# Local-attention stage of a small transformer: the order of TensorE's work within a step, and where the row sums, the cosine product, the sine product and the rotations stand

## The chip, the cores and the metric

The kernel runs on one core of a Trainium2 chip. The metric is the device time of one execution in microseconds (us). Before the change it is 4144.27 us, the median of three runs (4140.55 to 4147.69). The engines are called by their names: TensorE (PE in the rows; PEld is its weight load), VectorE (DVE), ScalarE (ACT), GpSimd (POOL) and SyncE (SP), which issues the transfers. Each engine works off its own instructions in order; the engines meet only at semaphores.

## The reference

The input is 8 sequences of 512 tokens with 128 features. A first stage is one pre-normalised attention with 16 heads; it is not touched. The second stage has 6 layers, each a local attention and a feed-forward part, each with a residual. What the change touches is the front half of the local attention:

```python
for i in range(DEPTH):                                   # 6
    x = attn_layer(shift_tokens(x), Wqkv[i], ...) + x
    x = ffn_layer(shift_tokens(x), ln_g[i], ...) + x
...
q, k, v = jnp.split(x @ Wqkv, 3, -1)                     # 16 heads of 64
q = l2norm(q) * qs                                       # k alike
q = q * cos * scale + rotate_half(q) * sin * scale       # k with 1 / scale
...
sim = jnp.einsum('bhwie,bhwje->bhwij', bq, bk2) * QK_SCALE   # windows of 32, keys of this and the last window
sim = jnp.where(mask, -big, sim)
out = jnp.einsum('bhwij,bhwje->bhwie', jax.nn.softmax(sim, -1), bv2)
return out_of_all_heads @ Wo
...
hg = layernorm(x) * g + bln ... ;  x = a * gelu(gate) @ W2 + b2
```

Everything is f32. The projections are done as three products of rounded parts (high by high, high by rest, rest by high).

## The kernel before, in words

Stage two is written with explicit semaphores and one instruction list for each engine (`build_stage2`). A layer goes through its 8 sequences, and a sequence through 8 steps `p`: a step projects queries and keys of one group of four heads for one half of the tokens (a unit), so a layer has 64 units. The work of a unit is spread over six steps, by fixed lags: in step n TensorE projects unit n, sums the squares of unit n-1 (`LAG_MIX` 1), scores unit n-3 (`LAG_SCORE` 3), transposes the probabilities of unit n-4 and multiplies them with the values (`LAG_VALUE` 4), and applies the output weights to unit n-5 (`LAG_WO` 5). After the 64 full steps of a layer come six short ones that drain the pipeline, then the feed-forward part; layer after layer the same.

The order within a step is the order in which `step` is written for each engine. TensorE before: rounded mask (L1188, adds the window's mask to the score banks), scores (L1198), transposes (L1178), projection (L1221 to L1223, twelve matmuls), values (L1233 to L1235), output weights (L1246 to L1249), probabilities by values (L1269), sums of squares (L1287). The projection of one unit lies in one PSUM tile, `s2_proj`, that is not doubled. ScalarE squares it (L946), VectorE multiplies it with the cosines (L1102) and then with the sines (L1107), and the next projection waits for both products. GpSimd adds the two halves of the squares (L837) and, once both products are there, combines them (the two rotations, L814); TensorE sums over each head (L1287); ScalarE makes the inverse norm out of it (L967, L973); VectorE multiplies (L792) and so writes `s2_qk`, which the scores read. The sums' bank `s2_bank` 0 is shared with the layer norm of the sequence before: in step 5 (`WO_STEP`, also called `LN_STEP`) its output is complete and fetched; in step 6 TensorE takes the mean (L1150) and VectorE centres (L1014); in step 7 TensorE takes the variance (L1154); ScalarE's logarithm (L886) frees the bank again. The sums of squares of steps 6 and 7 wait for the centring and for that logarithm:

```python
if full and not first and p == LN_STEP + 1:
    pe.wait_ge(S["f_xc"], l * NSEQ + s)
if full and not first and p == LN_STEP + 2:
    pe.wait_ge(S["f_log"], l * NSEQ + s)
```

`least` (L1043) takes the smallest score of each row (one call for each of two banks), `exponentials` (L917) the softmax numerators, `inverse_sum` (L1050) the inverse of the denominators, L823 divides. The output of a unit is rounded by ScalarE (L958, `y_high`), and VectorE takes the rest (L1070, `y_rest`), before the change one step later.

## Time and profile before

| | |
|---|---|
| time, median of three runs | 4144.27 us |
| the profiled execution's own time | 4145.04 us |
| its span (first to last instruction) | 4143.2 us |
| busy in the span: TensorE, weight loads | 3880.8 us (94%), 3037.8 us (73%) |
| busy: VectorE, ScalarE, GpSimd | 3144.8 (76%), 3146.7 (76%), 2543.9 us (61%) |
| projection's square (L946), 384 of them | first at 714.8 us, last at 4035.4 us |
| of one layer: first square to last | 714.80 to 1185.53 us, 63 intervals |

Busy times are of one engine over the whole span. In rows of the timeline the columns are start, duration, engine, line, operation, output and inputs, and in brackets the idle time before it and what ended it. A TensorE matmul's duration holds its fill and drain, so of matmuls in a row the distance of the starts counts.

### The profile page before, as it was taken

What the parts mean: (1) busy time and instruction counts of PE and PEld (TensorE: products, weight loads), DVE (VectorE), ACT (ScalarE), POOL (GpSimd) and SP (SyncE); (2) the same over time, 40 slices, a digit from 0 to 9 for tenths busy, and PEclk for the clock granted to TensorE, in tenths of its full rate; (3) what the DMA queues carried; (4) which work ended last, traced back from release to release, by engine and by line L of the source; (5) the groups of instructions that cost most, each with busy time, mean ns of one, the idle gap of its engine ahead of it and who ended that gap; (6) DMA issues with size and microseconds to landing.
All of it is one profiled execution on the core that took longest, in us unless ns stands there. A gap on an engine that the chain in (4) does not pass through costs nothing.

```text
span 4143.2 us, 192715 instructions
## 1 busy us (share of the span) xinstructions
PE 3880.8 (94%) x79584; PEld 3037.8 (73%) x79584; DVE 3144.8 (76%) x5678; ACT 3146.7 (76%) x10376; POOL 2543.9 (61%) x2584
## 2 busy tenths in 40 slices
PE   6888886999999999989999999999899999999998
PEld 3555554888866888848888668888488886688884
DVE  6778874888866888848888668888488886688884
ACT  5777775888865888848888658888388886588883
POOL 4766665766645666637666456666276664566660
PEclk9999998999999999999999999999999999999999
DMA  1000001111111111111111111111111111111110
GB/s 35 2 2 2 2 2 51 44 50 44 47 59 39 44 50 47 42 51 44 50 47 45 58 37 47 48 46 44 51 44 50 45 47 58 36 48 45 50 44 24
DMA packets 100984, 167.64 MB, mean 40 GB/s; under 512 B 26224, under 2 KB 33648, under 8 KB 99824
## 3 DMA queue, kind: packets, MB, share of 16 engines
q1 hardware_dynamic: 100080, 154.89, 12.7%
q8 instruction: 653, 10.70, 1.1%
q14 instruction: 251, 2.06, 0.2%
HBM read 26.13 MB, written 2.10 MB: 7 GB/s over the span
## 4 chain that ended last, share of the span: by engine, by line
PE 72%; issue 7%; POOL 3%; DVE 1%; ACT 0%; DMA 0%; SPq 0%; POOLq 0%; DVEq 0%; ACTq 0%
PE s_bank L1198 13%; PE s_bank L1269 10%; PE s_bank L1287 9%; PE s_bank L1178 6%; PE s_proj L1221 4%; PE s_proj L1222 4%; PE s_proj L1223 4%; PE s_bank L1246 2%; PE s_bank L1248 2%; PE s_bank L1249 2%; PE s_bank L1235 2%; PE s_bank L1234 2%; PE s_bank L1233 2%; PE s_bank L1188 2%; PE s_bank L1160 2%
## 5 line engine op out<-in xcount | busy, mean ns | idle before, releaser
L814 POOL TENSOR_TENSOR s_rotated<-s_rotated,s_by_sin 128x512 f32<-128x512 f32 x768 | 976.7, 1293 | 308.8 <-DVE s_by_sin L1107 308.7
L917 ACT ACTIVATE s_probs<-s_bank,s_neg_max 128x64 f32<-128x64 f32 x3072 | 900.3, 309 | 5.7 <-DVE s_neg_max L1043 5.7
L823 POOL TENSOR_TENSOR s_probs<-s_probs,s_rden 128x256 f32<-128x256 f32 x768 | 454.8, 613 | 651.1 <-DVE s_rden L1050 651.1
L1102 DVE TENSOR_TENSOR s_rotated<-s_proj,s_cos 128x1024 f32<-128x1024 f32 x384 | 469.1, 1222 | 268.1 <-ACT s_sq L946 262.6
L917 ACT ACTIVATION_READ_ACCUMULATOR s_probs<-s_bank,s_neg_max 128x1 f32 x3072 | 632.6, 206 | 0.0
L1198 PE MATMUL s_bank<-s_qk 32*32 32x64 f32 x49152 | 597.1, 224 | 10.3 <-issue 9.6
L1198 PEld LDWEIGHTS s_bank<-s_qk 32*32 32x32 f32 x49152 | 530.0, 103 | 96.8 <-issue 96.0
L792 DVE SCALAR_TENSOR_TENSOR s_qk<-s_inv_norm,s_rotated 128x512 f32<-128x512 f32 x768 | 573.5, 787 | 4.7 <-ACT s_inv_norm L973 4.5
L1221 PE MATMUL s_proj<-s_xs_high,s_w_high 128*128 128x256 f32 x1536 | 495.4, 323 | 66.6 <-POOL s_xs_rest L827 30.6
L213 POOL TENSOR_TENSOR s_probs<-s_probs,s_rden 128x384 f32<-128x384 f32 (+3 forms) x512 | 406.4, 802 | 207.6 <-DVE s_rden L406 203.8
L837 POOL TENSOR_TENSOR s_sq<-s_sq 128x512 f32<-128x512 f32 x384 | 491.8, 1281 | 59.6 <-ACT s_sq L946 59.6
L907 ACT ACTIVATE s_probs_t<-s_bank 64x512 f32<-64x512 f32 x384 | 227.1, 591 | 358.3 <-PE s_bank L1178 358.1
L1107 DVE TENSOR_TENSOR s_by_sin<-s_proj,s_sin 128x1024 f32<-128x1024 f32 x384 | 466.4, 1214 | 0.0
L946 ACT ACTIVATE s_sq<-s_proj 128x1024 f32<-128x1024 f32 x384 | 396.7, 1033 | 73.3 <-PE s_proj L1223 73.3
L1269 PE MATMUL s_bank<-s_probs_t,s_v 128*64 128x64 f32 x12288 | 451.0, 228 | 0.0
L1223 PE MATMUL s_proj<-s_xs_high,s_w_rest 128*128 128x256 f32 x1536 | 436.7, 284 | 0.0
L1222 PE MATMUL s_proj<-s_xs_rest,s_w_high 128*128 128x256 f32 x1536 | 436.1, 284 | 0.0
L1287 PE MATMUL s_bank<-s_sq,s_same_head 128*128 128x256 f32 x1536 | 435.4, 406 | 0.0
L1269 PEld LDWEIGHTS s_bank<-s_probs_t,s_v 128*64 128x64 f32 x12288 | 397.5, 140 | 51.7 <-issue 4.2
L1043 DVE TENSOR_REDUCE s_neg_max<-s_bank 128x4 f32<-128x256 f32 x768 | 291.6, 420 | 189.1 <-PE s_bank L1198 188.4
L1221 PEld LDWEIGHTS s_proj<-s_xs_high,s_w_high 128*128 128x128 f32 x1536 | 293.1, 191 | 99.9 <-issue 36.8
L295 ACT ACTIVATE s_probs<-s_bank,s_neg_max 128x384 f32<-128x384 f32 (+3 forms) x512 | 271.8, 533 | 89.4 <-DVE s_neg_max L397 85.8
(123 smaller groups left out, 8648.0 us busy)
## 6 DMA issues: line engine op xcount, KB each, us to landing
s_v<-s_v SPq DMA_DIRECT2D x384, 192.0 KB
s_v<-s_v SPq DMA_DIRECT2D x384, 64.0 KB
s_qk<-f_wqk SPq DMA_DIRECT2D x6, 1024.0 KB, 5.5
s_xs_raw<-u SPq DMA_DIRECT2D x48, 128.0 KB, 2.5
s_xf<-u SPq DMA_DIRECT2D x48, 128.0 KB, 2.4
s_xs_raw<-u SPq DMA_DIRECT2D x48, 127.8 KB, 2.8
s_xf<-u SPq DMA_DIRECT2D x48, 127.8 KB, 3.2
s_qk<-f_wv SPq DMA_DIRECT2D x6, 512.0 KB, 6.2
```

The lines of the kernel that those rows point to most:

```text
L792: last = nc.vector.scalar_tensor_tensor(qk[:, quad % 2, i, :, at:at + TOKS], by, NORM_CUT, rotated[:, par, i, :, :], ALU.min, ALU.mult)
L814: nc.gpsimd.tensor_tensor(rotated[:, par, :, half, :], rotated[:, par, :, half, :], by_sin[:, :, 1 - half, :], (ALU.subtract, ALU.add)[half])\
L837: nc.gpsimd.tensor_tensor(own[:, :, 0, :], own[:, :, 0, :], own[:, :, 1, :], ALU.add)\
L917: last = nc.scalar.activation(probs[:, par, h, b, :], score_bank[h][:, b * KEYS:(b + 1) * KEYS], ACT.Exp, scale=-1.0, bias=neg_max[:, par, ...
L1102: nc.vector.tensor_tensor(rotated[:, par, :, :, :], proj_ps[:, :, :, :], rot_cos[:, :, :, toks], ALU.mult).then_inc(S["prod_done"], 1)
L1107: nc.vector.tensor_tensor(by_sin[:, :, :, :], proj_ps[:, :, :, :], rot_sin[:, :, :, toks], ALU.mult).then_inc(S["prod_done"], 1)
L1198: last = nc.tensor.matmul(score_bank[e][to:to + WIN, w * KEYS:(w + 1) * KEYS], qk[rows, quad % 2, 0, c, WIN + at:WIN + at + WIN], qk[rows, ...
L1221: nc.tensor.matmul(proj_ps[:, i, c, :], w[0], xs_high[:, s % 2, at:at + TOKS], start=True, stop=False)
L1222: nc.tensor.matmul(proj_ps[:, i, c, :], w[0], xs_rest[:, s % 2, at:at + TOKS], start=False, stop=False)
L1223: last = nc.tensor.matmul(proj_ps[:, i, c, :], w[1], xs_high[:, s % 2, at:at + TOKS], start=False, stop=True)
L1269: last = nc.tensor.matmul(mixed[HD * h:HD * (h + 1), pair, t, :, e, :], v[:, cols, (half * NT + t) * 2 + e, at:at + HD], probs_t[:, e, t, ...
L1287: last = nc.tensor.matmul(ss_bank[:, i * TOKS:(i + 1) * TOKS], same_head[:, :], sq[:, place(p, LAG_MIX)[2], i, 0, :], start=True, stop=True)
```

## The change

- TensorE's step is written in another order: scores, transposes, sums of squares, output weights, values, probabilities by values, projection, rounded mask. The mask that is added last is that of the next step's scores. The layer norm's mean and variance move to steps 5 and 6, ahead of the projection.
- The mask and the identity that brings it in are fp32r and not bf16.
- ScalarE squares at the end of its step, behind `y_high`; the logarithm of the sums stands between the two banks of exponentials; the logarithm of the variance leads step 7.
- VectorE multiplies with the cosines at the end of a step, behind the square, and with the sines in the next step; the second `least` stands behind the copy of the transposes; `y_rest` stands in the same step as `y_high`; the layer norm's `divide` ends step 7 and `scale_shift` ends step 0.
- GpSimd's rotations belong to the unit one step older (`LAG_NORM` and not `LAG_MIX`).
- The squares and `y_high` have one buffer and not two, the sine products two and not one.

```diff
-        band_b = sb("s2_band_b", [P, 2, NW * KEYS], BF16)
+        band_r = sb("s2_band_r", [P, 2, NW * KEYS], F32R)
...
-        sq = sb("s2_sq", [P, 2, 2, 2, TOKS])
-        by_sin = sb("s2_by_sin", [P, 2, 2, TOKS])
+        sq = sb("s2_sq", [P, 2, 2, TOKS])
+        by_sin = sb("s2_by_sin", [P, 2, 2, 2, TOKS])
...
-        y_high = sb("s2_y_high", [P, 2, 2, TOKS], F32R)
+        y_high = sb("s2_y_high", [P, 2, TOKS], F32R)
@@ GpSimd
-        par = place(p, LAG_MIX)[2]
+        par = place(p, LAG_NORM)[2]
         nc.gpsimd.tensor_tensor(rotated[:, par, :, half, :], rotated[:, par, :, half, :],
-                                by_sin[:, :, 1 - half, :], (ALU.subtract, ALU.add)[half])\
+                                by_sin[:, par, :, 1 - half, :], (ALU.subtract, ALU.add)[half])\
...
         pool.wait_ge(S["sq_done"], m + 1)
-        own = sq[:, place(p, LAG_MIX)[2], :, :, :]
-        nc.gpsimd.tensor_tensor(own[:, :, 0, :], own[:, :, 0, :], own[:, :, 1, :], ALU.add)\
+        nc.gpsimd.tensor_tensor(sq[:, :, 0, :], sq[:, :, 0, :], sq[:, :, 1, :], ALU.add)\
           .then_inc(S["sqadd_done"], 1)
-        pool.wait_ge(S["prod_done"], 2 * m + 2)
+    if live(s, p, LAG_NORM, first):
+        pool.wait_ge(S["prod_done"], 2 * (n - LAG_NORM) + 2)
         rotate(0)
         rotate(1)
@@ ScalarE
+    if ln and p == LN_STEP + 2:
+        log_var(f)
     if live(s, p, LAG_VALUE, first):
         keys_down()
     if live(s, p, LAG_SCORE, first):
         exponentials(0)
+    if live(s, p, LAG_MIX, first):
+        m, par = n - LAG_MIX, place(p, LAG_MIX)[2]
+        act.wait_ge(S["ss_done"], m + 1)
...
+        nc.scalar.activation(inv_norm[:, par, :, :].rearrange("p a t -> p (a t)"), ss_bank[:, :], ACT.Ln,
+    if ln and p == LN_STEP + 1:
+        centred_square(f)
     if live(s, p, LAG_SCORE, first):
         exponentials(1)
-    if ln and p == LN_STEP + 1:
-    if ln and p == LN_STEP + 2:
...
     if full:
-        act.wait_ge(S["proj_done"], n + 1)
-        if not (first and p < 2):
-            act.wait_ge(S["ss_done"], n - 1)
-        nc.scalar.activation(sq[:, place(p, 0)[2], :, :, :], proj_ps[:, :, :, :], ACT.Square)\
...
         act.wait_ge(S["v_mm"], n + 1)
         nc.scalar.activation(v[:, p // TILES, 2 * (p % TILES), :], tr_bank[:, :], ACT.Copy)\
...
-        if not (first and p < LAG_VALUE + 2):
-            act.wait_ge(S["wo_done"], m - 1)
-        nc.scalar.activation(y_high[:, place(p, LAG_VALUE)[2], :, :],
+        if not (first and p == LAG_VALUE):
+            act.wait_ge(S["wo_done"], m)
+        nc.scalar.activation(y_high[:, :, :],
...
+    if full:
+        act.wait_ge(S["proj_done"], n + 1)
+        if not (first and p == 0):
+            act.wait_ge(S["ss_done"], n)
+        nc.scalar.activation(sq[:, :, :, :], proj_ps[:, :, :, :], ACT.Square)\
+          .then_inc(S["sq_done"], 1)
...
@@ VectorE
     if score:
         least(0)
-        least(1)
         nc.vector.tensor_copy(probs_t[KEYS:P, :, :, :, 1, :].rearrange("p e t h q -> p (e t h) q"),
...
-    if live(s, p, LAG_WO, first):
...
+    if score:
+        least(1)
     if ln and p == LN_STEP + 1:
         centre(l * NSEQ + s - 1)
+    if live(s, p, LAG_MIX, first):
+        m = n - LAG_MIX
+        if not (first and p < LAG_MIX + 2):
+            dve.wait_ge(S["add_done"], 2 * m - 2)
+        nc.vector.tensor_tensor(by_sin[:, par, :, :, :], proj_ps[:, :, :, :],
+                                rot_sin[:, :, :, half * TOKS:(half + 1) * TOKS], ALU.mult)\
...
         write_qk(p).then_inc(S["norm_done"], 1)
-    if not first and s > 1 and p == 0:
-        divide(l, s - 2)
-        scale_shift(l, s - 2)
     if score:
         inverse_sum(0)
         inverse_sum(1)
+    if live(s, p, LAG_VALUE, first):
...
+        nc.vector.tensor_tensor(y_rest[:, :, :], y_bank[:, :].rearrange("p (a t) -> p a t", a=2),
     if not first and p == WO_STEP - 1:
...
     if full:
         _, half, par = place(p, 0)
-        toks = slice(half * TOKS, (half + 1) * TOKS)
         dve.wait_ge(S["sq_done"], n + 1)
         if not (first and p < 2):
             dve.wait_ge(S["norm_done"], n - 1)
-        nc.vector.tensor_tensor(rotated[:, par, :, :, :], proj_ps[:, :, :, :], rot_cos[:, :, :, toks],
-                                ALU.mult).then_inc(S["prod_done"], 1)
-        if not (first and p == 0):
-            dve.wait_ge(S["add_done"], 2 * n)
-        nc.vector.tensor_tensor(by_sin[:, :, :, :], proj_ps[:, :, :, :], rot_sin[:, :, :, toks],
-                                ALU.mult).then_inc(S["prod_done"], 1)
+        nc.vector.tensor_tensor(rotated[:, par, :, :, :], proj_ps[:, :, :, :],
+                                rot_cos[:, :, :, half * TOKS:(half + 1) * TOKS], ALU.mult)\
+          .then_inc(S["prod_done"], 1)
+    if ln and p == LN_STEP + 2:
+        divide(l, s - 1)
+    if not first and s > 1 and p == 0:
+        scale_shift(l, s - 2)
@@ TensorE
     if live(s, p, LAG_SCORE, first):
...
-        pe.wait_ge(S["norm_done"], m + 1)
-        if not (first and p == LAG_SCORE):
-            pe.wait_ge(S["exp_done"], 2 * m)
-        for e in range(2):
-            nc.tensor.matmul(score_bank[e][:, 0:NW * KEYS], ident_b[:, :], band_b[:, 1 if half or e else 0, :],
...
     if live(s, p, LAG_VALUE, first):
         transposes()
-    if full and not first and p in (LN_STEP + 1, LN_STEP + 2):
-        pe.wait_ge(S["log_done"], n - 1)
-        (ffn_mean if p == LN_STEP + 1 else ffn_var)(l * NSEQ + s - 1)
+    if live(s, p, LAG_MIX, first):
+        m = n - LAG_MIX
+        pe.wait_ge(S["sqadd_done"], m + 1)
+        if not (first and p == LAG_MIX):
+            pe.wait_ge(S["log_done"], m)
+        if full and not first and p == LN_STEP + 1:
+            pe.wait_ge(S["f_xc"], l * NSEQ + s)
+        if full and not first and p == LN_STEP + 2:
+            pe.wait_ge(S["f_log"], l * NSEQ + s)
+        for i in range(2):
+            last = nc.tensor.matmul(ss_bank[:, i * TOKS:(i + 1) * TOKS], same_head[:, :],
+                                    sq[:, i, 0, :], start=True, stop=True)
+        last.then_inc(S["ss_done"], 1)
+    if live(s, p, LAG_WO, first):
...
     if full:
...
-        if not (first and p == 0):
-            pe.wait_ge(S["prod_done"], 2 * n)
...
-    if full:
...
-    if live(s, p, LAG_WO, first):
...
-    if live(s, p, LAG_MIX, first):
...
+    if full and not first and p in (LN_STEP, LN_STEP + 1):
+        pe.wait_ge(S["log_done"], n)
+        (ffn_mean if p == LN_STEP else ffn_var)(l * NSEQ + s - 1)
+    if full:
+        if not (first and p == 0):
+            pe.wait_ge(S["prod_done"], 2 * n)
+        quad, half, _ = place(p, 0)
+        at = WIN + half * TOKS
...
+    if live(s, p, LAG_SCORE - 1, first):
+        half = place(p, LAG_SCORE - 1)[1]
+        pe.wait_ge(S["norm_done"], n + 1 - LAG_SCORE + 1)
+        if not (first and p == LAG_SCORE - 1):
+            pe.wait_ge(S["exp_done"], 2 * (n + 1 - LAG_SCORE))
+        for e in range(2):
+            nc.tensor.matmul(score_bank[e][:, 0:NW * KEYS], ident_r[:, :], band_r[:, 1 if half or e else 0, :],
```

TensorE, an ordinary step before (rows of the list, with the semaphores each waits for; `s_proj` is the projection, `s_sq` the squares, `s_probs_t` the transposed probabilities):

```order
L1188 MATMUL s_bank<-s_band_b,s_ident_b 128x256 [waits s2_exp_done,s2_norm_done]
...
L1198 MATMUL s_bank<-s_qk 32x64 x64
...
L1178 MATMUL s_bank<-s_ident,s_probs 128x128 [waits s2_v_done]
...
L1221 MATMUL s_proj<-s_xs_high,s_w_high 128x256 [waits s2_prod_done]
...
L1233 MATMUL s_bank<-s_w_high,s_xs_high 128x512 [waits s2_v_done,s2_pt_second,s2_pt_first]
...
L1246 MATMUL s_bank<-s_y_high,s_w_high 128x256 [waits s2_y_rest,s2_y_done]
...
L1269 MATMUL s_bank<-s_probs_t,s_v 64x2x32 x15
L1287 MATMUL s_bank<-s_sq,s_same_head 128x256 [waits s2_log_done,s2_sqadd_done]
```

The same step in the changed kernel:

```order
L1190 MATMUL s_bank<-s_qk 32x64 x64
...
L1176 MATMUL s_bank<-s_ident,s_probs 128x128 [waits s2_v_done]
...
L1211 MATMUL s_bank<-s_sq,s_same_head 128x256 [waits s2_log_done,s2_sqadd_done]
...
L1223 MATMUL s_bank<-s_y_high,s_w_high 128x256 [waits s2_y_rest,s2_y_done]
...
L1238 MATMUL s_bank<-s_w_high,s_xs_high 128x512 [waits s2_v_done,s2_pt_second,s2_pt_first]
...
L1259 MATMUL s_bank<-s_probs_t,s_v 64x2x32 x15
...
L1277 MATMUL s_proj<-s_xs_high,s_w_high 128x256 [waits s2_prod_done]
...
L1289 MATMUL s_bank<-s_band_r,s_ident_r 128x256 [waits s2_exp_done,s2_norm_done]
```

The projection went from fourth place to next to last, the mask from first to last, and the sums of squares from last to third. Between the projection of a unit and the sums of its squares there stood a whole step; now there stand the mask, the scores and the transposes.

VectorE in step 6, where the layer norm's centring (`s_xc`) stands, before:

```order
L1043 TENSOR_REDUCE s_neg_max<-s_bank 128x4 [waits s2_score_done] x2
L1062 COPY s_probs_t<-s_bank 64x16x32 [waits s2_tr_done,s2_pv_done]
L1070 TENSOR_TENSOR s_y_rest<-s_bank,s_y_high 128x512 [waits s2_wo_done,s2_y_done]
L1014 TENSOR_TENSOR s_xc<-s_xf,s_bank 128x512 [waits s2_f_mean]
...
L1102 TENSOR_TENSOR s_rotated<-s_proj,s_cos 128x1024 [waits s2_norm_done,s2_sq_done]
L1106 REGISTER_ALU
L1107 TENSOR_TENSOR s_by_sin<-s_proj,s_sin 128x1024 [waits s2_add_done]
```

And in the changed kernel, from the end of step 5:

```order
L1100 TENSOR_TENSOR s_rotated<-s_proj,s_cos 128x1024 [waits s2_norm_done,s2_sq_done]
L1037 REGISTER_ALU
L1038 TENSOR_REDUCE s_neg_max<-s_bank 128x4 [waits s2_score_done]
L1056 COPY s_probs_t<-s_bank 64x16x32 [waits s2_tr_done,s2_pv_done]
L1038 TENSOR_REDUCE s_neg_max<-s_bank 128x4 [waits s2_score_done]
L1009 TENSOR_TENSOR s_xc<-s_xf,s_bank 128x512 [waits s2_f_mean]
L1068 ISA
L1069 TENSOR_TENSOR s_by_sin<-s_proj,s_sin 128x1024 [waits s2_add_done]
```

The centring stands behind the same two reductions and the same copy as before; ahead of these stands the cosine product, which waits for the square of the projection that TensorE has just ended. TensorE's sums of step 6 wait for the centring, and they stand third in its step, no longer last:

```order
L1176 MATMUL s_bank<-s_ident,s_probs 128x128 x3
L1211 MATMUL s_bank<-s_sq,s_same_head 128x256 [waits s2_f_xc,s2_log_done,s2_sqadd_done]
L1211 MATMUL s_bank<-s_sq,s_same_head 128x256
L1223 MATMUL s_bank<-s_y_high,s_w_high 128x256 [waits s2_y_rest,s2_y_done]
...
L1152 MATMUL s_bank<-s_rstd,s_mean_w 128x512 [waits s2_f_sq,s2_log_done]
```

Behind the sums stand the output weights and all that follows in the step, the variance and the projection among it.

## Rows read from the trace of the kernel before

**Rows 1.** Chain's shares; then one layer's steps: length, PE, PEld, DVE, ACT, POOL busy.

```profile
PE 72%; issue 7%; POOL 3%; DVE 1%; ACT 0%; DMA 0%; SPq 0%; POOLq 0%; DVEq 0%; ACTq 0%
...
714.80:1185.50 470.70, 463.41 (x11636) 398.61 (x11635) 392.91 (x639) 396.20 (x1372) 321.62 (x317) 0.99 0.17 47
```

**Rows 2.** Timeline, TensorE, one ordinary step from mask to mask.

```profile
1519.78 0.38 PE L1188 MATMUL s_bank<-s_band_b,s_ident_b 128*128 128x256 bf16 x2
...
1520.09 1.57 PE L1198 MATMUL s_bank<-s_qk 32*32 32x64 f32 x128
...
1521.66 0.65 PE L1178 MATMUL s_bank<-s_ident,s_probs 128*128 128x128 f32 x4
...
1522.07 0.37 PE L1221 MATMUL s_proj<-s_xs_high,s_w_high 128*128 128x256 f32 x1
...
1523.47 0.28 PE L1223 MATMUL s_proj<-s_xs_high,s_w_rest 128*128 128x256 f32 x1
...
1523.59 0.40 PE L1233 MATMUL s_bank<-s_w_high,s_xs_high 128*128 128x512 f32 x1
...
1524.30 0.28 PE L1246 MATMUL s_bank<-s_y_high,s_w_high 128*128 128x256 f32 x1
...
1525.10 1.15 PE L1269 MATMUL s_bank<-s_probs_t,s_v 128*64 128x64 f32 x32
...
1526.18 1.13 PE L1287 MATMUL s_bank<-s_sq,s_same_head 128*128 128x256 f32 x4
...
1527.15 0.38 PE L1188 MATMUL s_bank<-s_band_b,s_ident_b 128*128 128x256 bf16 x2
```

**Rows 3.** Timeline at a layer's start, where each engine waits for the one before.

```profile
1281.62 0.28 PE L1223 MATMUL s_proj<-s_xs_high,s_w_rest 128*128 128x256 f32 x1
...
1281.94 1.02 ACT L946 ACTIVATE s_sq<-s_proj 128x1024 f32<-128x1024 f32 x1 [4.89 <-PE s_proj L1223]
...
1282.99 1.23 DVE L1102 TENSOR_TENSOR s_rotated<-s_proj,s_cos 128x1024 f32<-128x1024 f32 x1 [3.55 <-ACT s_sq L946]
...
1283.04 1.27 POOL L837 TENSOR_TENSOR s_sq<-s_sq 128x512 f32<-128x512 f32 x1 [4.58 <-ACT s_sq L946]
...
1284.13 1.22 DVE L1107 TENSOR_TENSOR s_by_sin<-s_proj,s_sin 128x1024 f32<-128x1024 f32 x1
...
1285.40 0.19 PEld L1221 LDWEIGHTS s_proj<-s_xs_high,s_w_high 128*128 128x128 f32 x1 [3.25 <-DVE s_by_sin L1107]
...
1285.40 0.39 PE L1221 MATMUL s_proj<-s_xs_high,s_w_high 128*128 128x256 f32 x1 [2.81 <-DVE s_by_sin L1107]
...
1285.62 0.28 PE L1222 MATMUL s_proj<-s_xs_rest,s_w_high 128*128 128x256 f32 x1
```

**Rows 4.** Timeline where TensorE waits for GpSimd.

```profile
1301.77 1.18 POOL L823 TENSOR_TENSOR s_probs<-s_probs,s_rden 128x256 f32<-128x256 f32 x2
...
1303.08 0.54 PE L1178 MATMUL s_bank<-s_ident,s_probs 128*128 128x128 f32 x3 [0.52 <-POOL s_probs L823]
```

**Rows 5.** Timeline, VectorE in step 6 of a sequence.

```profile
1498.00 0.76 DVE L1043 TENSOR_REDUCE s_neg_max<-s_bank 128x4 f32<-128x256 f32 x2 [0.27 <-PE s_bank L1198]
1498.83 0.69 DVE L1062 COPY s_probs_t<-s_bank 64x512 f32<-64x512 f32 x1
...
1500.16 0.68 DVE L1014 TENSOR_TENSOR s_xc<-s_xf,s_bank 128x512 f32<-128x512 f32 x1
```

**Rows 6.** Costliest groups: the rotations on GpSimd (busy us, mean ns of one).

```profile
L814 POOL TENSOR_TENSOR s_rotated<-s_rotated,s_by_sin 128x512 f32<-128x512 f32 x768 | 976.7, 1293 | 308.8 <-DVE s_by_sin L1107 308.7
```

**Rows 7.** Who waited for whom, TensorE: total us, times, longest.

```profile
PE s_bank L1246 <- DVE s_y_rest L1070: 40.4, 24, 1.8
```

**Rows 8.** The divide's durations (ns min/median/max), from its line.

```profile
L1019 DVE TENSOR_TENSOR s_xc<-s_xc,s_rstd x48: 681/684/4141, 828.4 to 4091.5; 128x512 f32<-128x512 f32 x48
```

**Rows 9.** Landing of the layer norm's input after its issue, second transfer.

```profile
DMA to landing us min/median/max: 2.2/2.7/4.2
```

**Rows 10.** As in Rows 1, in the draining steps; 0.53 is the granted clock.

```profile
1201.00:1203.60 2.60, 2.60 (x37) 2.26 (x35) 0.91 (x4) 0.94 (x7) 1.18 (x2) 0.53 0.02 6
```

106 lines of the change are left out of this document (45 added, 61 removed).

## The prediction

> **What bounds the kernel now.** I read the shares of the chain first, then the busy times over one layer's steps, then TensorE's timeline of one ordinary step, and last the places where an engine really waits. The chain is TensorE for 72% of the span, and in the 64 steps of a layer TensorE is busy for 463.41 of 470.70 us [rows 1]. The timeline shows what that means for a step: from mask to mask 7.37 us, and every piece starts where the one before lets it: mask 0.31, scores 1.57, transposes 0.41, projection 1.52, values 0.71, output weights 0.80, probabilities by values 1.08, sums of squares 0.97, which add up to 7.37 [rows 2]. So TensorE waits for nobody in an ordinary step; the kernel is bound by the sum of its TensorE work, and ScalarE and VectorE (396.20 and 392.91 us of the same 470.70, some 6.2 us a step [rows 1]) have about 1.2 us of slack in each. TensorE does wait in the drain of a layer, four times, 24 in all and 40.4 us together, for `y_rest` [rows 7].
>
> The reader should keep one thing from this: the change takes no work off TensorE. It can gain only in drain and fill, and it loses wherever the new order makes TensorE wait.
>
> **The sums of squares, every step.** Before, a whole step lay between a projection and the sums of its squares. Now mask, scores and transposes lie between. Call T0 the end of the projection's last matmul (its start plus 0.28 [rows 2]). The mask may start 0.12 after that last start, at T0 - 0.16, so TensorE has done mask, scores and transposes at T0 - 0.16 + 0.31 + 1.57 + 0.41 = T0 + 2.13. The sums need the square and GpSimd's add. At a layer's start these run one behind the other with everybody waiting: last projection matmul ends 1281.90, square starts 1281.94, takes 1.02, the add starts 0.08 later and takes 1.27 [rows 3]; from GpSimd's end (1302.95) to TensorE's start (1303.08) it is 0.13 [rows 4]. That is T0 + 0.04 + 1.02 + 0.08 + 1.27 + 0.13 = T0 + 2.54. TensorE waits 0.41. A matmul that ends a wait is followed by the next only 0.22 later (1285.40 to 1285.62), where matmuls in a row stand 0.12 apart, since its weight load starts with it and not before [rows 3]: 0.10 more. An ordinary step grows by 0.51 to 7.88. Nothing hides that: the loop from sums to output weights, values, probabilities by values, projection, square, add and back to the sums goes through one program order on TensorE, and the slack of the other engines doesn't enter. Of 63 intervals of a layer 56 are of this kind (the first few, which fill the pipeline, taken alike): 28.6 us a layer.
>
> The Trainium skill ("TensorE: Matmul & The Clock Gate", "Step-by-step: what each phase is for") says that TensorE pulls weight loads ahead of matmuls in flight. By that the 0.10 would be hidden and the sum 38 us lower (4357). In the row the load starts at 1285.40 together with its matmul; I go by the row.
>
> **The sums in step 6.** There they wait for the centring as well. VectorE comes to it thus: the cosine product starts at T0 + 1.09 (1282.99 against 1281.90), the next instruction 1.14 later [rows 3], at T0 + 2.23; one reduction 0.38 (half of 0.76), the copy 0.69, the other reduction 0.38, the centring 0.68 [rows 5]: T0 + 4.36, and 0.05 to TensorE (1285.35 to 1285.40 [rows 3]): T0 + 4.41. With the 0.10 that is 2.38 more than T0 + 2.13. Before, the sums stood last in the step, long behind the centring. Seven sequences of a layer have such a step: 16.7 us a layer. In step 7 the sums wait for the variance's logarithm, which now leads ScalarE's step; behind square and exponential it ends by about T0 + 2.4, under the 2.54 that is waited for anyway: 0.
>
> **Divide and shift.** The divide now ends VectorE's step 7, ahead of the next step's reductions. Alone it takes 0.68 [rows 8]; then reduction and copy end at T0 + 4.0, and the values' product, which needs the copy, is due at 2.64 + 0.97 + 0.80 = T0 + 4.41: cost 0. But it meets the rotations on GpSimd, which start at about T0 + 2.5 and take 1.29 for a half [rows 6]; held behind a half it ends 0.68 after T0 + 3.8, the copy at T0 + 5.5, and TensorE waits 1.1. The median of 684 ns with a largest of 4141 [rows 8] says that both happen. I take 0.45, nearer to the median: 3.2 us a layer.
>
> **What is hidden.** The sine product runs from T0 + 3.7 to 4.9 and the projection needs it at T0 + 6.2: 1.3 us of cover; without it TensorE would wait for what is missing. ScalarE must reach the square at T0 + 7.88; from the transposes (T0 + 2.3) it has at most its 6.2 us less the square's 1.02, so it is there by T0 + 7.5. The rotations now start right behind the add and end at about T0 + 5.0, the products by the inverse norm (two) follow, and the mask needs them at T0 + 7.7. The fp32r mask isn't in the trace; two fp32r matmuls of 256 columns are 0.24 at the projection's distance against 0.31 for the bf16 pair with the switch behind it [rows 2], so it lies between a gain of 0.07 and a loss of about 0.10, and either falls into the 0.41 that TensorE waits: 0. The layer norm's mean stands about 4 us earlier; its input lands 2.7 and at most 4.2 us after its issue [rows 9], which is early in step 5, and the mean is due at T0 + 6.2: 0. The values' moves on SyncE's queue are issued behind a copy that comes no later in the step. Single buffers for squares and `y_high` are free before they are written, since sums and output weights stand ahead in TensorE's step.
>
> **Fill and drain.** The first projection of a layer comes behind the values' product: 0.7 a layer. In the drain the four waits for `y_rest` go (40.4 / 24 = 1.68 each [rows 7], 6.7 a layer), since it is made a step earlier. Late next are the copies of the transposes, which the product with the values needs. What else stood behind the last projection (values, output weights, probabilities by values, sums: 3.56) now stands ahead of it. The gain is between 0, if the softmax chain of the drain takes it all back, and 10.3; I take 7.5, near the measured waits.
>
> **Sum.** 28.6 + 16.7 + 3.2 + 0.7 - 7.5 = 41.7 us a layer, 250 us in six. The profiled execution took 4145.04 us, 0.8 above the median: 4395 us, 6% slower.
>
> **Rivals.**
> 1. *The sums' wait is covered.* If square and add come in by T0 + 2.13 the ordinary steps lose nothing, and 6 x 28.6 = 171 us fall away: 4224 us. For it: the durations of rows 3 are from a layer's start, and GpSimd's spans are rough. Against it: 0.41 is a quarter of square and add together.
> 2. *TensorE's clock falls too.* In the drain, behind waits of 1.7 us, a stretch of 2.6 us ran at a granted clock of 0.53, the 1.2 GHz level [rows 10]. If each wait of step 6 (2.3 us) brought one, that is 1.3 us, 42 times: 4450 us. Against it: the other waits of the drain brought none.
> 3. *The divide is held behind a rotation each time.* 1.1 and not 0.45, 42 times: 4422 us. The Trainium skill ("SBUF — State Buffer", "Who interferes with whom") says so: a VectorE instruction with two inputs in SBUF and a GpSimd instruction that reads SBUF block each other for the whole instruction. The largest divide in rows 8 fits that, the median doesn't show it.
> 4. *Faster: the drain decides.* If the sums never waited, the drain's 7.5 less the 0.7 would be left, 41 us: 4104 us. It decides from the point where the 63 intervals of a layer grow by less than 6.8 us together, 0.11 each. Switching between kinds of matmul could pay some of that back (the projection's first matmul stands 0.08 too far from its second, by 1.52 against twelve times 0.12), but step 6 alone takes 16.7.
>
> **How the numbers follow.** Forecast 0.72, rivals in order 0.10, 0.06, 0.07, 0.05. The range of 4290 to 4470 holds the forecast with its bounds (no 0.10 and no divide: 4337; square and add 0.1 shorter as well: 4300), rivals 2 and 3, and leaves out 1 and 4. Within 0.2% (8 us, what measurements of this kernel can tell from no change) only a half gain of rival 4 could end: faster 0.04, same 0.02, slower 0.94.
>
> **What would show it.** Right: steps 7.8 to 7.9 us apart, TensorE's sums waiting for GpSimd's add some 0.4 us in each, 2.3 us for the centring in step 6, no wait for `y_rest` in the drain. Wrong: steps at 7.4 us with sums that find the add done (rival 1), the clock below 0.9 in the steps (2), reductions in step 0 behind a long divide (3), or layers shorter than before (4). The forecast fails if the squares are summed without a wait.

## The result, and the profile after

The changed kernel takes 4410.11 us (median of four runs, 4406.26 to 4415.9); the kernel before took 4142.41 us in the same comparison (4137.79 to 4147.69). The ratio is 1.0648, with a 95% interval of 1.0632 to 1.0664: 6.5% slower. 4395 was predicted, with a range of 4290 to 4470. The profiled execution has a span of 4406.0 us against 4143.2, that is 262.8 us more.

First the chain of the page and the busy times of one layer's steps, 63 intervals from square to square as in [rows 1] (length, then PE, PEld, DVE, ACT, POOL busy, granted clock, DMA share, GB/s):

```profile
PE 37%; issue 18%; DVE 13%; POOL 9%; ACT 5%; DVEq 0%; DMA 0%; POOLq 0%; SPq 0%; ACTq 0%
...
1336.36:1853.21 516.85, 484.97 (x11671) 407.87 (x11671) 386.94 (x640) 394.84 (x1374) 320.14 (x316) 0.98 0.15 42
```

TensorE's share of the chain fell from 72% to 37%, and what came in is the way from projection over square, add and products back to TensorE. In the layer TensorE is busy for 485 of 517 us: 32 us idle, where there were 7. Its busy time grew by 22 us with the same matmuls; part of that is a lower clock, as will be seen.

An ordinary step, on TensorE, then what the other engines do between its projection and its sums (timeline: start, duration, engine, line, operation; in brackets the idle time before and who ended it):

```profile
1601.96 0.28 PE L1279 MATMUL s_proj<-s_xs_high,s_w_rest 128*128 128x256 f32 x1
1602.08 0.40 PE L1289 MATMUL s_bank<-s_band_r,s_ident_r 128*128 128x256 f32 x2
1602.41 1.47 PE L1190 MATMUL s_bank<-s_qk 32*32 32x64 f32 x128
1603.88 0.65 PE L1176 MATMUL s_bank<-s_ident,s_probs 128*128 128x128 f32 x4
1604.72 1.13 PE L1211 MATMUL s_bank<-s_sq,s_same_head 128*128 128x256 f32 x4 [0.19 <-POOL s_sq L835]
1605.50 0.47 PE L1223 MATMUL s_bank<-s_y_high,s_w_high 128*128 128x256 f32 x1
...
1606.39 0.39 PE L1238 MATMUL s_bank<-s_w_high,s_xs_high 128*128 128x512 f32 x1
...
1607.16 1.15 PE L1259 MATMUL s_bank<-s_probs_t,s_v 128*64 128x64 f32 x32
1608.24 0.39 PE L1277 MATMUL s_proj<-s_xs_high,s_w_high 128*128 128x256 f32 x1
...
1609.77 0.40 PE L1289 MATMUL s_bank<-s_band_r,s_ident_r 128*128 128x256 f32 x2
```

```profile
1602.28 1.02 ACT L963 ACTIVATE s_sq<-s_proj 128x1024 f32<-128x1024 f32 x1 [0.55 <-PE s_proj L1279]
...
1603.38 1.28 POOL L835 TENSOR_TENSOR s_sq<-s_sq 128x512 f32<-128x512 f32 x1 [0.85 <-ACT s_sq L963]
```

From mask to mask it is 7.69 us where [rows 2] have 7.37. The projection's last matmul starts at 1601.96 and ends 0.28 later, so T0 is 1602.24. The transposes hold TensorE for 0.41 as before, so the sums would be due at 1604.29; the add ends at 1604.66, and they start at 1604.72. They are 0.43 us late. (The bracket shows only 0.19: idle time counts from the modelled end of a matmul, so a late start is read from the distance of starts.)

Step 6, where the sums also wait for the centring: VectorE, TensorE, and two such steps whole, a long and a short one (columns as above):

```profile
1635.02 1.23 DVE L1100 TENSOR_TENSOR s_rotated<-s_proj,s_cos 128x1024 f32<-128x1024 f32 x1 [2.08 <-ACT s_sq L963]
1636.16 0.41 DVE L1038 TENSOR_REDUCE s_neg_max<-s_bank 128x4 f32<-128x256 f32 x1
1636.60 0.69 DVE L1056 COPY s_probs_t<-s_bank 64x512 f32<-64x512 f32 x1
1637.33 0.42 DVE L1038 TENSOR_REDUCE s_neg_max<-s_bank 128x4 f32<-128x256 f32 x1
1637.67 0.68 DVE L1009 TENSOR_TENSOR s_xc<-s_xf,s_bank 128x512 f32<-128x512 f32 x1
```

```profile
1638.49 1.10 PE L1211 MATMUL s_bank<-s_sq,s_same_head 128*128 128x256 f32 x4 [2.28 <-DVE s_xc L1009]
```

```profile
883.30:895.45 12.15, 9.86 (x195) 7.96 (x194) 6.56 (x11) 6.89 (x24) 4.96 (x5) 0.86 0.09 28
1633.96:1644.58 10.62, 8.34 (x195) 6.80 (x193) 6.56 (x11) 6.77 (x24) 4.95 (x5) 1.00 0.08 22
```

The two steps hold the same work. Of the 42 steps of this kind 21 take about 10.64 us and 21 about 12.15; in the long ones TensorE's granted clock is 0.86 over the step, because behind the wait it works for a while at the lower of its two levels (1.2 instead of 2.4 GHz) and is busy 1.5 us longer (9.86 and not 8.34).

And who waited for whom on TensorE (total us, times, longest), against [rows 7]:

```profile
PEld s_bank L1211 <- POOL s_sq L835: 151.7, 318, 2.8
...
PE s_bank L1211 <- DVE s_xc L1009: 95.4, 42, 2.3
...
PE s_bank L1211 <- POOL s_sq L835: 66.6, 192, 2.5
```

No wait for `y_rest` is left. Taken together from the squares' starts, before against after, per layer:

| part of a layer | before | after | difference |
|---|---|---|---|
| first five intervals (fill) | 31.1 | 36.8 | +5.6 |
| 37 intervals of the other steps (mostly 7.33 before, 7.70 after; step 0: 7.53 and 7.92) | 274.5 | 287.6 | +13.1 |
| steps 5, 6 and 7 of seven sequences | 164.6 | 193.7 | +29.2 |
| first to last square | 470.1 | 518.1 | +48.0 |
| last square to the next layer's first | 99.95 | 95.5 | -4.5 |

Six layers give +288, five gaps -22; the first square is 3.6 us later, and behind the last one 6.3 us are saved: 263.

### The profile page after: what moved, and what is told of

It reads as the page before. It is cut to its first block, busy times and chain, and to the rows that moved or that the text cites. A ratio compares the mean times of both kernels' runs of the same rounds, so it can differ in the third digit from the quotient of the medians.

```text
span 4406.0 us, 192781 instructions
## 1 busy us (share of the span) xinstructions
PE 4000.5 (91%) x79584; PEld 3083.7 (70%) x79584; DVE 3106.6 (71%) x5678; ACT 3129.9 (71%) x10376; POOL 2551.7 (58%) x2584
## 4 chain that ended last, share of the span: by engine, by line
PE 37%; issue 18%; DVE 13%; POOL 9%; ACT 5%; DVEq 0%; DMA 0%; POOLq 0%; SPq 0%; ACTq 0%
PE s_bank L1211 6%; PE s_bank L1259 6%; POOL s_sq L835 6%; ACT s_sq L963 5%; DVE s_qk L791 4%; DVE s_by_sin L1069 4%; PE s_proj L1277 3%; PE s_proj L1279 3%; POOL s_probs L822 3%; PE s_proj L1278 3%; DVE s_neg_max L1038 2%; PE s_bank L1158 2%; PE s_bank L1190 2%; PE s_bank L1238 1%; PE s_bank L1240 1%
## 5 line engine op out<-in xcount | busy, mean ns | idle before, releaser
L813 POOL TENSOR_TENSOR s_rotated<-s_rotated,s_by_sin 128x512 f32<-128x512 f32 x768 | 996.4, 1318 | 0.0
L916 ACT ACTIVATE s_probs<-s_bank,s_neg_max 128x64 f32<-128x64 f32 x3072 | 914.5, 314 | 18.7 <-DVE s_neg_max L1038 17.3
L916 ACT ACTIVATION_READ_ACCUMULATOR s_probs<-s_bank,s_neg_max 128x1 f32 x3072 | 643.4, 209 | 0.0
L1190 PE MATMUL s_bank<-s_qk 32*32 32x64 f32 x49152 | 581.6, 224 | 17.3 <-issue 17.3
L1190 PEld LDWEIGHTS s_bank<-s_qk 32*32 32x32 f32 x49152 | 514.5, 103 | 77.1 <-issue 25.2
L791 DVE SCALAR_TENSOR_TENSOR s_qk<-s_inv_norm,s_rotated 128x512 f32<-128x512 f32 x768 | 541.2, 746 | 15.0 <-POOL s_rotated L813 15.0
L1211 PEld LDWEIGHTS s_bank<-s_sq,s_same_head 128*128 128x128 f32 x1536 | 263.1, 191 | 282.2 <-POOL s_sq L835 151.7
L1088 DVE TENSOR_TENSOR s_y_rest<-s_bank,s_y_high 128x512 fp32r<-128x512 f32 x384 | 264.3, 688 | 232.8 <-ACT s_y_high L956 232.5
L1038 DVE TENSOR_REDUCE s_neg_max<-s_bank 128x4 f32<-128x256 f32 x768 | 321.8, 420 | 45.9 <-PE s_bank L1190 34.1
```

Of the source, the lines that this page charges most:

```text
L791: last = nc.vector.scalar_tensor_tensor(qk[:, quad % 2, i, :, at:at + TOKS], by, NORM_CUT, rotated[:, par, i, :, :], ALU.min, ALU.mult)
L813: nc.gpsimd.tensor_tensor(rotated[:, par, :, half, :], rotated[:, par, :, half, :], by_sin[:, par, :, 1 - half, :], (ALU.subtract, ALU.add ...
L916: last = nc.scalar.activation(probs[:, par, h, b, :], score_bank[h][:, b * KEYS:(b + 1) * KEYS], ACT.Exp, scale=-1.0, bias=neg_max[:, par, ...
L1190: last = nc.tensor.matmul(score_bank[e][to:to + WIN, w * KEYS:(w + 1) * KEYS], qk[rows, quad % 2, 0, c, WIN + at:WIN + at + WIN], qk[rows, ...
L1211: last = nc.tensor.matmul(ss_bank[:, i * TOKS:(i + 1) * TOKS], same_head[:, :], sq[:, i, 0, :], start=True, stop=True)
```

## The experiments

The theory is that of the prediction: TensorE meets two new waits, for the add in every step and for the centring in step 6, and both cost more where the clock falls behind them. Each was taken away by itself. All ratios are against the kernel before.

**Centring earlier.**

```diff
-                if ln and p == LN_STEP + 1:
-                    centre(l * NSEQ + s - 1)
                 if live(s, p, LAG_MIX, first):
...
+                if ln and p == LN_STEP:
+                    centre(l * NSEQ + s - 1)
                 if full:
                     _, half, par = place(p, 0)
                     dve.wait_ge(S["sq_done"], n + 1)
```

> The changed kernel, with VectorE's centring of the layer norm moved from its place behind the second copy of step 6 to the end of the same engine's queue in step 5, ahead of the products of the rotation. Theory: TensorE's wait of 2.3 us for it goes, so step 6 comes down from 10.6 or 12.2 us (22 and 20 of 42 in the profile) to that of the other steps, about 7.7 us; the longer kind was TensorE's clock falling behind that wait, so both kinds go together: (2.9 x 22 + 4.5 x 20) = 154 us at most, less up to 0.7 us x 42 for the products that now stand behind the centring in step 5: 4260 to 4300 us. Rival (the long kind of step 6 has another cause than the wait, as GpSimd's or a transfer's being late): 62 to 90 us at most, and steps of 12 us remain in the trace.

Measured: 4292.87 us, 1.0350 [1.0333, 1.0367]. 117 us less than the changed kernel, 2.8 for each of 42 steps 6. They all take 8.56 us now, the long kind is gone. (8.56 and not the 7.7 expected: the variance's matmuls stand in that step, as the mean's do in step 5, which is 8.57 too. The whole gain came out near the lower end for the reason that step 6 never had 7.7 to fall to.)

**Matmuls in the wait for the centring.**

```diff
                     if full and not first and p == LN_STEP + 1:
+                        pe.wait_ge(S["y_rest"], n - LAG_WO + 1)
+                        for _ in range(16):
+                            nc.tensor.matmul(y_bank[:, 0:TOKS], ident_r[:, :], band_r[:, 0, :], start=True, stop=True)
                         pe.wait_ge(S["f_xc"], l * NSEQ + s)
```

> The changed kernel, with 16 matmuls of 256 columns into a bank that is free then (their result is written over and used nowhere) ahead of TensorE's wait for the centring in step 6: at 0.12 us each they fill 1.9 of its 2.3 us. Theory (the second kind of step 6, 12.15 and not 10.63 us in 20 of 42, is the clock that falls behind an idle stretch): the second kind goes or becomes rare, and the first stays: about 30 us less, 4370 to 4390 us. Rival (the second kind has another cause, as a late transfer): both kinds stay, within 12 us of 4410, or above by what the matmuls add.

Measured: 4375.06 us, 1.0566 [1.0547, 1.0584], 35 us less with 672 matmuls more. All 42 steps 6 take 10.6 us, none 12.15. So the second kind is the fall of TensorE's clock behind an idle wait, and of the 2.8 us a step 6 that the centring costs, some 0.8 are the clock: 1.53 us in every second one.

**Matmuls in the waits of the fill.**

```diff
+                    if first and p in (LAG_MIX, LAG_MIX + 1):
+                        for _ in range(16):
+                            nc.tensor.matmul(y_bank[:, 0:TOKS], ident_r[:, :], band_r[:, 0, :], start=True, stop=True)
                     pe.wait_ge(S["sqadd_done"], m + 1)
```

> The changed kernel, with 16 matmuls of 256 columns (their result is used nowhere) ahead of TensorE's wait for GpSimd's add in the second and third step of each layer, where it waits 2.5 us and then works at half the clock. Theory (3 of the 5.6 us that a layer's first five steps lost are the clock, which fell in that wait): the first two intervals come down from 7.25 us to about 5.7 each, 2 x 1.5 x 6 = 18 us less: 4388 to 4398 us. Rival (the clock is low there for other reasons, as the stretch between two layers): intervals and time unchanged, within 8 us of 4410.

Measured: 4373.32 us, 1.0549 [1.0534, 1.0564], 37 us less, twice what was expected. The first two intervals are 5.72 each as expected, and a layer's first five 34.0 and not 36.8: 17 us in six. The rest lies behind the fill, by the squares' starts: the layers' later intervals together 5 us, the gaps between layers 9, the first square 3. In the five gaps together the clock stood at its lower level for 13.7 us here and for 30.8 in the changed kernel; but it did so for 50.2 in the version with matmuls in the wait for the centring, whose gaps are as long as those of the changed kernel. So why these moved is open. In the changed kernel the stretch behind such a wait reads thus (columns as above, clock 0.57):

```profile
1346.00:1350.00 4.00, 3.98 (x14) 3.42 (x15) 2.31 (x3) 1.28 (x2) 2.43 (x2) 0.57 0.02 4
```

**Sums that need no add.**

```diff
+                        act.wait_ge(S["sqadd_done"], n)
                     nc.scalar.activation(sq[:, :, :, :], proj_ps[:, :, :, :], ACT.Square)\
...
-                    pe.wait_ge(S["sqadd_done"], m + 1)
...
-                                                sq[:, i, 0, :], start=True, stop=True)
+                                                fixed[:, :], start=True, stop=True)
```

> The changed kernel, but TensorE sums a constant tile instead of the added squares and no longer waits for GpSimd's add (ScalarE's logarithm waits for the add instead). The true norms are left out of the computation; instructions and their number are the same. Theory: the exposed 0.33 us of an ordinary step goes (7.70 to about 7.37), and the fill of a layer gains some 3 to 5 us; step 6 stays, since the centring is still waited for. 51 x 0.33 + 4 = 21 us a layer, 125 us in six: about 4260 to 4310 us. Rival (the sums' wait only shows time that TensorE would lose elsewhere, as to ScalarE's logarithm, which still has to wait for the add): within 40 us of 4410.

(What waits for the add in place of TensorE is ScalarE's next square and not its logarithm.)

Measured: 4326.26 us, 1.0444 [1.0426, 1.0461], 84 us less where 100 to 150 were expected. The commonest intervals fall to 7.24 us, 0.46 below 7.70 and more than expected: from the transposes to the sums it is 0.49 us where it was 0.84, and the sums hold TensorE for 0.68 and not 0.78. The fill falls to 32 to 33; the long and short steps 6 stay (18 and 24). It is less in sum since not all steps follow: step 0 stays at 7.92, step 4 at 7.69, step 1 comes only to 7.57. (These are of the shortest of the four executions, 4309.14 us.) What stands nearly as late as the add in these steps is in the list of waits:

```profile
PE s_bank L1291 <- DVE s_qk L792: 22.0, 40, 1.3
...
PE s_bank L1240 <- DVE s_probs_t L1059: 13.0, 30, 0.5
```

L1240 is the values' product, and all its 30 waits for VectorE's copy of the transposes (L1059) are in steps 0: there the divide stands ahead of the copy, and in step 1 `scale_shift` does. L1291 is the mask; 30 of its 40 waits lead into step 4, where VectorE's products by the inverse norm (L792) come late. Why they do is seen in the changed kernel, in step 3 and then in a step 4:

```profile
1614.79 1.34 POOL L826 TENSOR_TENSOR s_xs_rest<-s_xs_raw,s_xs_high 128x544 fp32r<-128x544 f32 x1
...
1614.87 2.42 DVE L791 SCALAR_TENSOR_TENSOR s_qk<-s_inv_norm,s_rotated 128x512 f32<-128x512 f32 x2
...
1622.58 1.29 DVE L791 SCALAR_TENSOR_TENSOR s_qk<-s_inv_norm,s_rotated 128x512 f32<-128x512 f32 x2
```

The first of the two products starts while GpSimd makes the rest of the next tokens (L826), and takes 1.82 us: the 1.27 that GpSimd still needs, and 0.55. So it is in 42 of the 768 products; the other 726 take 0.68.

**Sums behind the output weights.** Only these two are exchanged.

```diff
                     transposes()
-                if live(s, p, LAG_MIX, first):
...
-                    last.then_inc(S["ss_done"], 1)
                 if live(s, p, LAG_WO, first):
...
                     last.then_inc(S["wo_done"], 1)
+                if live(s, p, LAG_MIX, first):
...
+                    last.then_inc(S["ss_done"], 1)
```

> The changed kernel, with the sums of squares exchanged with the output weights behind them in TensorE's step: transposes, output weights (0.80 us), sums, values. Unlike the version with the sums just ahead of the projection, two pieces still stand between the transposes and the values' product, which waits for the copies of the transposes. Theory: square and add are late by some 0.35 us, less than the 0.80 that now stands ahead of the sums, so ordinary steps come down from 7.70 to 7.25 to 7.37 us; step 6 still waits for the centring, 0.8 us less: some 9.8 us, with or without the fall of the clock. 51 x 0.35 to 0.45 + 7 x 0.8 + 2 of the fill = 25 to 30 us a layer: 4220 to 4265 us. Rival (TensorE loses the time between kinds of matmul in whatever order the steps have): above 4350.

Measured: 4273.7 us, 1.0322 [1.0303, 1.034], 136 us less. Ordinary steps 7.24, step 6 9.92 in all 42: its wait is 1.6 us now and no fall of the clock follows. In ordinary steps the order alone costs nothing; the wait did. Steps 0, 1 and 4 stay at 7.92, 7.56 and 7.70, for the same two waits for VectorE as in the version before. An ordinary step here, without a wait:

```profile
1641.96 0.39 PE L1289 MATMUL s_bank<-s_band_r,s_ident_r 128*128 128x256 f32 x2
1642.28 1.47 PE L1190 MATMUL s_bank<-s_qk 32*32 32x64 f32 x128
1643.75 0.65 PE L1176 MATMUL s_bank<-s_ident,s_probs 128*128 128x128 f32 x4
1644.16 0.37 PE L1208 MATMUL s_bank<-s_y_high,s_w_high 128*128 128x256 f32 x1
...
1644.94 1.03 PE L1226 MATMUL s_bank<-s_sq,s_same_head 128*128 128x256 f32 x4
1645.62 0.58 PE L1238 MATMUL s_bank<-s_w_high,s_xs_high 128*128 128x512 f32 x1
```

The sums hold TensorE for 0.68 here (1644.94 to 1645.62) and for 0.78 in the changed kernel, where they end a wait (1604.72 to 1605.50): the 0.10 of a weight load that isn't ahead, since there the second sum follows the first by 0.32 and here by 0.22.

**Both waits away.** The two edits above together.

> The version with the sums behind the output weights and, beside that, the centring at the end of VectorE's step 5. Theory: both exposed waits are gone, so the two gains add up: 4293 of the centring alone less 100 to 135 of the ordinary steps and the fill: 4160 to 4195 us, within 1.3% of the kernel before. Rival (one of the two waits only hides the other, or a third wait takes their place): above 4230.

Measured: 4207.79 us, 1.0158 [1.0138, 1.0178]; between the two expectations. The gains add up to 202 of 253 us, since the sums behind the output weights had taken a part of the centring's wait already (its step 6 fell by 1.8, not by 2.8). Of the some 60 us that are left against the kernel before, half is the fill (36.5 and not 31.1 us a layer). Steps 0, 1 and 4 with their waits for VectorE are some 40 more, the other steps 10, and the gaps and the end behind the last layer give back 23.

**Sums ahead of the projection.**

```diff
                     transposes()
-                if live(s, p, LAG_MIX, first):
...
+                    (ffn_mean if p == LN_STEP + 1 else ffn_var)(l * NSEQ + s - 1)
                 if live(s, p, LAG_WO, first):
...
                     last.then_inc(S["pv_done"], 1)
-                if full and not first and p in (LN_STEP, LN_STEP + 1):
...
+                if live(s, p, LAG_MIX, first):
```

> The changed kernel, with the sums of squares moved in TensorE's step from behind the transposes to just ahead of the projection (with the layer norm's mean and variance and the logarithms of both where they stood before the change); everything else of the change stays. Theory (the sums right behind the transposes expose square and GpSimd's add in every step, and the centring in step 6): about 4.2 us of TensorE work now stand between the transposes and the sums, so nobody waits: ordinary steps 7.70 to about 7.37 us, step 6 from 10.6 or 12.2 to about 7.4 + 0.9 of the mean, the fill of a layer as before the change; the drain keeps its gain of about 4.5 us a layer. About 4110 to 4135 us, at or a little below the 4142 of the kernel before. Rival (the new order of the kinds of matmul, or the mask behind the projection, costs by itself): stays above 4300.

Measured: 4355.12 us, 1.0501 [1.0484, 1.0519]. A miss: the time is the rival's, the reason isn't. Its waits on TensorE:

```profile
PE s_bank L1227 <- ACT s_probs_t L906: 118.4, 228, 1.0
PE s_bank L1227 <- DVE s_probs_t L1056: 51.7, 42, 1.6
```

L1227 is the values' product, which writes the bank that the copies of the transposes must have emptied. Only the output weights stand between now, and the product comes some 0.6 us too early in each step: from the output weights to it are 1.42 us, where they hold TensorE for 0.79 with nothing to wait for. Steps are 7.97. (ScalarE's order went back with it too: the logarithm stands behind `y_high` here.) I had moved the sums out of one wait and taken the cover off another. That led to the exchange with the output weights.

**Only `y_rest`, in the kernel before.**

```diff
                       .then_inc(S["pt_second"], 1)
-                if live(s, p, LAG_WO, first):
-                    m, par = n - LAG_WO, place(p, LAG_WO)[2]
...
                                             ALU.mult).then_inc(S["prod_done"], 1)
+                if live(s, p, LAG_VALUE, first):
+                    m, par = n - LAG_VALUE, place(p, LAG_VALUE)[2]
```

> The kernel before, with one thing of the change: the rest of the output's split (y_rest) is made on VectorE in the same step as its high part, behind the sine product, and not at the head of the next step. Theory (the change's gain in the drain is that TensorE no longer waits for y_rest there, 24 waits, 40.4 us): 4100 to 4125 us. Rival (the drain is bound by the softmax chain, and what stands late next takes the 40 us back): within 8 us of 4142.

Measured: 4126.48 us, 0.9955 [0.9938, 0.9971]: 0.45% faster than the kernel before, and the best of all versions. TensorE's 24 waits for `y_rest` are gone, the gaps between layers are 4.5 us shorter (95.5), while a layer's steps are 1.6 us longer. Of 40 us some 18 arrive.

**That, and the mask in fp32r.** The mask's type alone, in the kernel before, has no time: the larger mask did not fit into SBUF. Here `y_high` gets one buffer, as in the change, which makes the room.

```diff
-        ident_b = sb("s2_ident_b", [P, P], BF16)
-        band_b = sb("s2_band_b", [P, 2, NW * KEYS], BF16)
+        ident_b = sb("s2_ident_b", [P, P], F32R)
+        band_b = sb("s2_band_b", [P, 2, NW * KEYS], F32R)
```

> The kernel before with two things of the change: y_rest in the step of its high part (as in the earlier version, 4126 us) and the mask's product in fp32r; y_high has a single buffer, as in the change, which makes the room. Theory (behind a bf16 mask the scores take 1.57 us, behind the fp32r mask 1.47 in the changed kernel's rows; here TensorE is the bound in nearly every step): 0.08 to 0.10 us in some 370 steps less: 4088 to 4100 us, faster than both kernels. Rival (the 0.10 belongs to the place of the mask behind the projection, not to its type): within 8 us of 4126.

Measured: 4134.97 us, 0.9972 [0.996, 0.9983]. It is 9 us above 4126, just outside the rival's 8, and far from the theory's 4100: no gain. The step shows why. Its mask takes 0.51 and no longer 0.31, the sums ahead of it 0.78 and no longer 0.97, the scores 1.57 as before:

```profile
1521.72 1.13 PE L1287 MATMUL s_bank<-s_sq,s_same_head 128*128 128x256 f32 x4
1522.50 0.58 PE L1188 MATMUL s_bank<-s_band_b,s_ident_b 128*128 128x256 f32 x2
1523.01 1.57 PE L1198 MATMUL s_bank<-s_qk 32*32 32x64 f32 x128
1524.57 0.65 PE L1178 MATMUL s_bank<-s_ident,s_probs 128*128 128x128 f32 x4
```

**The changed kernel with the mask in bf16.** The opposite edit.

> The changed kernel with the mask's product in bf16, as it was before. Theory: TensorE comes to the sums 0.10 us later than with fp32r, but waits some 0.4 us for the add there, so the end does not move: ordinary steps stay at 7.70 us, 4405 to 4418 us. Rival (the add is not what TensorE's step is set by): some 370 x 0.10 = 37 us more, 4440 to 4450.

Measured: 4407.23 us, 1.0638 [1.0621, 1.0655]: the same as the change, as expected. But the scores take 1.47 us behind a bf16 mask too. So TensorE did not come to the sums later, as the theory had it: the run shows that the mask's place decides on the scores' time and not its type, and does not show that the wait would swallow a difference.

**Sums ahead of the product with the values,** in the version with `y_rest` moved.

> The kernel before with y_rest in the step of its high part (4126 us), and in TensorE's step the sums of squares exchanged with the product of probabilities and values, so that a small-tile product and no longer the sums stands ahead of the mask. Theory (0.10 to 0.13 us of a TensorE-bound step belong to which kind of matmul follows which, the sums ahead of the mask above all; no wait is near, since the add has been done for 2 us by then): 0.05 to 0.13 us less in some 370 steps, 4078 to 4108 us. Rival (the gain belongs to another pair, as projection and mask): within 10 us of 4126.

Measured: 4180.92 us, 1.009 [1.0071, 1.0109]. Wrong as a forecast, and half right as a mechanism: ordinary steps do fall, to about 7.22 us, but not by the sums, which take 0.96 and took 0.97. The output weights take 0.70 and not 0.79, the scores 1.49 to 1.53 and not 1.57. And TensorE stands still within the scores far more often, with no releaser in the profile:

```profile
PE s_bank L1198 <- issue: 60.3, 59, 2.4
```

In the version that it was made from it was 21.5 us in 30 times; steps with such a stop take 8 to 10.7 us. The packets of the trace tell what it waits for: two DMA queues are marked as carrying instructions, and on the one with the most of them (queue 8, 652 packets of 16 KiB) a packet has landed 1.20 to 1.61 us before the end of each of these stops, 59 of 59 here and 30 of 30 there. Of moments picked blindly 7% have such a landing before them. So TensorE had run out of instructions; this is read from the coincidence, and no run changed it. Why the packets come late more often in this order is open.

## Why the prediction was right, point by point

- **The sums' wait, +0.51 a step: right, on a base that moved.** The chain from T0 was 2.48 us (2.54 predicted), TensorE was ready at T0 + 2.05 (2.13), so it waited 0.43 (0.41), and the late weight load cost 0.10 (0.10). But the step without the wait is not 7.37: in the new order the scores take 1.47 and not 1.57, the sums 0.68 ahead of fp32r matmuls and not 0.97 ahead of the mask, the output weights and values 0.15 more. The pieces of the new order add up to 7.16 (the two versions without the wait run at 7.24). So an ordinary step is 7.70 and not 7.88: the step of the prediction that failed here is that TensorE's pieces keep their times in the new order, whose change rival 4 named and I priced at nothing. The Trainium skill ("TensorE: Matmul & The Clock Gate", "Step-by-step: what each phase is for") has weight loads pulled ahead of matmuls in flight; the trace agrees where nothing is waited for (the sums' load started 0.11 us ahead of its matmul in the version with the sums behind the output weights), but not at the semaphore, where load and matmul started 0.01 apart. Nor does it in the kernel before: there the sums waited for nothing, behind the small matmuls of probabilities by values, and load and matmul started together all the same, the second sum 0.32 behind the first. So a wait is not the only thing that keeps a load from being ahead.
- **Step 6, +2.38: mechanism right, size too small.** The square of that step starts at 1633.96, so T0 is 1633.92, and the sums start at T0 + 4.57 (4.41 predicted). Beyond the ordinary wait the centring was priced at 2.38 - 0.51 = 1.87 and cost 2.8 (117 us by the experiment): 2.1 of waiting, and the clock, which fell in half of the steps. That is rival 2, to which I gave 0.06. What I counted against it, the drain's waits that brought no fall, were other waits: 1.7 us, not 2.3.
- **The fill "taken alike", +2.5 a layer: mis-sized.** 5.6. There TensorE has nothing ahead of the sums but the projection, waits 2.5 us for the add, and the clock falls as well; about half of the 5.6 is the clock. In the fourth interval the mask also waits 1.56 for VectorE's products by the inverse norm, where it waited 0.35 before.
- **The divide, +0.45 a sequence: it cost 0.22, by another way.** Step 0 is 7.92 against 7.70 elsewhere. Before, it was no longer than the others: from the last matmul of one projection to that of the next TensorE took 7.25 in step 0, against 7.32 to 7.34 in steps 1 to 5. (By the squares it was 7.53 against 7.33, but there a square started 1.47 behind its projection in most steps and 1.18 in step 7.) The divide was not held behind a rotation as the prediction and rival 3 had it (its line first, ns min/median/max, against [rows 8]; then step 0):

```profile
L1014 DVE TENSOR_TENSOR s_xc<-s_xc,s_rstd x48: 693/734/1248, 838.2 to 4354.3; 128x512 f32<-128x512 f32 x48
```

```profile
1653.38 1.28 POOL L835 TENSOR_TENSOR s_sq<-s_sq 128x512 f32<-128x512 f32 x1 [1.27 <-ACT s_sq L963]
...
1654.48 0.73 DVE L1014 TENSOR_TENSOR s_xc<-s_xc,s_rstd 128x512 f32<-128x512 f32 x1
...
1655.58 0.69 DVE L1056 COPY s_probs_t<-s_bank 64x512 f32<-64x512 f32 x1
...
1656.52 0.47 PE L1238 MATMUL s_bank<-s_w_high,s_xs_high 128*128 128x512 f32 x1
```

  It starts at T0 + 2.24, while GpSimd still adds squares (in 47 of 48 cases some GpSimd instruction runs), and takes what that one still needs, 0.19 in the median, and 0.55; so the rotation comes behind it. The copy then ends at T0 + 4.03, as the prediction's sum without a rotation had it (4.0). But the values' product, which it put at T0 + 4.41, is due at T0 + 4.14 in steps whose copy ends at T0 + 3.38, because the sums come a little earlier and are shorter than 0.97; in step 0 it starts at T0 + 4.28. With a load that is not ahead that is 0.22. Where the sums do not wait, the same lateness costs 0.68 (7.92 against 7.24). The Trainium skill ("SBUF — State Buffer", "Who interferes with whom") would have the divide blocked by a GpSimd instruction that runs; the trace agrees, but 0.19 of it were left and not a whole rotation.
- **The drain, -7.5 and +0.7 for the first projection: too large.** -4.5 a gap. The experiment with `y_rest` alone gives the same 4.5, so this one part is enough for the whole gain there; the rest of the 6.7 us of waits is taken back by what stands next in the drain.
- **What is hidden** held: no wait for the sine product, the mean or the values' moves grew to a size that the list of waits shows, and the mask's type made no difference. One wait of that paragraph did grow, the mask's for the products by the inverse norm: 3.9 us in all before, 17.2 now, once in the fill and once in the drain of each layer.

The sum came out 13 us below the profiled span's growth, and that it came so near is luck in part, since errors of both signs met. A layer's steps 6 were too cheap by 7 x 0.93 = 6.5 us, the fill by 3.1, the drain by 2.6; the ordinary wait was too dear by 58 x 0.51 less the 21.4 measured, 8.2, and the divide by 3.2 less 1.5, 1.7. That leaves 2.3 us a layer, 14 in six.

## What to carry to other kernels

In a kernel bound by one engine, moving a consumer closer to its producer costs the part of the chain that is no longer covered, once per step, and that can be read before: write the start of each piece relative to one event (T0) from rows where the engines wait for each other anyway. Look at what else is covered by the piece that is moved: the sums were cover for the copies of the transposes too, and one exchange of neighbours was worth more than a move to a place that looked safe. When one wait is taken away, the next late piece sets the step: here it was VectorE, behind its own divide and behind GpSimd. A wait of TensorE is priced twice where the clock can fall behind it, and a few idle matmuls in the wait can show which part that is.

## What the runs showed of the hardware

- Behind waits of 2.3 us TensorE's clock fell in 21 of 42 cases, at 1.53 us each; behind 1.6 us, in the same place of the same step, in none of 42; with matmuls in the wait in none of 42.
- How long a run of matmuls holds TensorE depends on its neighbours by 0.1 to 0.3 us: 128 score matmuls took 1.57 us behind a mask that follows the sums and 1.47 behind one that follows the projection, in bf16 and in fp32r alike. The same four sums took 0.97 between the product with the values and a bf16 mask, 0.78 between that product and an fp32r mask, 0.68 between the output weights and the values' product.
- A VectorE instruction with two inputs in SBUF that started beside a running GpSimd instruction took what that one still needed and 0.55 us: 42 products by the inverse norm 1.82 (1.27 left) where 726 took 0.68, 42 divides 0.73 (0.19 left).
- TensorE can stop within a run of small matmuls with no releaser in the profile: 60.3 us in 59 stops in one version, 21.5 in 30 in the one it was made from. Each ended 1.20 to 1.61 us behind the landing of a packet of instructions.
